# First block of a two-part transformer layer on eight cores: rows ahead of weights, a first chunk transposed by matmul, another unit order, and another placement of shares

## The diff under test

The first block's rows get four load buffers and four buffers of normalized rows, in the `xT` buffer that the first block doesn't use; all its loads run on that ring. The two small tables are loaded after the fourth row tile. The weight queue waits for the second row tile, and from its third weight on for the transfer two ahead of it. VectorE takes the statistics of a tile before it normalizes the one before, and only the first eight tiles go ahead of the units; the rest go one per unit. The first chunk is transposed by TensorE, as a matmul against an identity matrix into PSUM, and ScalarE copies it into `xT`; later chunks go by DMA as before. The first block runs its channel tiles 0 to 3 together, chunk by chunk, and the other twelve with the chunk innermost. `PLACE` now gives shares 5, 2, 6, 3, 7, 1, 4, 0 to cores 0 to 7. Left out of the diff are semaphores, the waits for the two small tables that move to their users, and counts that follow.

```diff
@@ -43,7 +43,8 @@
     ((4, 3, 3),),
 )
 MAX_OWN = 24 * 128
-PLACE = (0, 1, 6, 7, 2, 3, 4, 5)
+PLACE = (5, 2, 6, 3, 7, 1, 4, 0)
+EARLY = 8
 
 
 class Plan:
...
@@ -64,8 +65,9 @@
                       for i in range(self.npre + 1)]
         self.nu = self.unit0[-1]
         self.npc = self.nu // NCT
-        self.units = [(b, ct, h) for b in range(self.npre) for ct in range(NCT)
-                      for h in range(len(self.blocks[b]))]
+        self.t1 = self.tile0[1]
+        self.units = [(b, ct, h) for b in range(self.npre)
+                      for ct, h in self.unit_order(b)]
         self.ounit0 = [sum(NCT * len(b) for b in own[:i]) for i in range(self.nown + 1)]
         self.nou = self.ounit0[-1]
         self.ounits = [(o, ct, h) for o in range(self.nown) for ct in range(NCT)
...
@@ -80,6 +82,43 @@
         self.z0 = [sum(2 * (31 + n) for n in self.ntl[:c]) for c in range(self.nch + 1)]
         self.second_ln = self.tile0[nb - 1] if self.nown == 2 else self.ntiles
 
+    def unit_order(self, b):
+
+        n = len(self.blocks[b])
+        lead = 4 if b == 0 else 0
+        return ([(ct, h) for h in range(n) for ct in range(lead)]
+                + [(ct, h) for ct in range(lead, NCT) for h in range(n)])
+
+    def early(self):
+
+        return min(EARLY, self.t1) if self.npre else self.t1
+
+    def ln_tile(self, m, step):
+
+        b, ct, h = self.units[m]
+        r = m - self.unit0[b]
+        if b == 0:
+            if self.early() + r < self.t1:
+                return self.early() + r
+            r -= 4 * len(self.blocks[0])
+            if r < 0 or r % 3 != step:
+                return None
+            j = r // 3
+        else:
+            if h != step:
+                return None
+            j = ct
+        return self.tile0[b + 1] + j if j < sum(self.blocks[b + 1]) else None
+
+    def ring(self, L):
+
+        return 0 if L < self.t1 else 2 if L >= self.second_ln else 1
+
+    def ring_prev(self, L):
+
+        prev = L - 4 if L < self.t1 else L - 2
+        return prev if prev >= 0 and self.ring(prev) == self.ring(L) else None
+
     def block_of_tile(self, L):
         b = 0
         while L >= self.tile0[b + 1]:
...
@@ -88,9 +127,12 @@
 
     def xt_count(self, j, L):
 
-        return (L - j) // 4 + 1 if L >= j else 0
+
+        return sum(1 for k in range(self.blocks[0][0], L + 1) if k % 4 == j)
 
     def units_done(self, b, ct):
+        if b == 0 and ct < 4:
+            return 4 * (len(self.blocks[0]) - 1) + ct + 1
         return self.unit0[b] + len(self.blocks[b]) * (ct + 1)
 
     def ounits_done(self, o, ct):
...
@@ -228,6 +274,10 @@
                for i in range(2)]
         xnb2 = [at(f"xnbs{i}", XT1 + 49152 + 4096 * i, [128, D], BF16)
                 for i in range(2)]
+        xs = [[at(f"xs{f}_{i}", (XT0, XT1)[1 - f] + 8192 * i, [128, D], F32)
+               for i in range(4)] for f in range(2)]
+        xns = [[at(f"xns{f}_{i}", (XT0, XT1)[1 - f] + 32768 + 4096 * i, [128, D],
+                   BF16) for i in range(4)] for f in range(2)]
         r2b = [at(f"r2b{i}", EVR + 2048 * i, [128, 512], F32) for i in range(4)]
         phb = [at(f"phb{i}", EVR + 8192 + 2048 * i, [128, 512], F32)
                for i in range(4)]
...
@@ -320,29 +372,33 @@
             return t[:, first * 2048:(first + n) * 2048].rearrange(
                 "p (dc t) -> p dc t", t=n * 128)
 
+        def xrow(P, L):
+            return (xs[P.buf[0]][L % 4], xb[L % 2], xb2[L % 2])[P.ring(L)]
+
+        def xnrow(P, L):
+            return (xns[P.buf[0]][L % 4], xnb[L % 2], xnb2[L % 2])[P.ring(L)]
+
         def sync_program(e, P):
-            e.dma_start(out=sg_sb[:, :], in_=sg_in).then_inc(s_const, 16)
-            e.dma_start(out=su_sb[:, :], in_=su_in).then_inc(s_const, 16)
-
-            def xrow(L):
-                return xb[L % 2] if L < P.second_ln else xb2[L % 2]
-
             def transpose_x(L):
                 b, tt = P.block_of_tile(L)
                 h = 0
                 while tt >= P.chunk_tile[b][h + 1]:
                     h += 1
-                e.wait_ge(s_ln, 3 * (L + 1))
+                e.wait_ge(s_xn, L + 1)
                 if b >= 2 and tt == 0:
                     e.wait_ge(s_vmm, P.unit0[b - 1])
-                if L >= 4:
-                    e.wait_ge(s_xT[L % 4], 16 * (L // 4))
+                if b == 1 and tt == 0:
+                    e.wait_ge(s_tmm, P.blocks[0][0])
+                    for k in range(4):
+                        e.wait_ge(s_xT[k], 16 * P.xt_count(k, P.t1 - 1))
+                had = P.xt_count(L % 4, L - 1)
+                if had:
+                    e.wait_ge(s_xT[L % 4], 16 * had)
                 j = tt - P.chunk_tile[b][h]
                 e.dma_start_transpose(
                     chunk_view(xT[P.buf[b]], P.chunk_tile[b][h],
                                P.blocks[b][h])[:, :, j * 128:(j + 1) * 128],
-                    (xnb if L < P.second_ln else xnb2)[L % 2][:, :]
-                ).then_inc(s_xT[L % 4], 16)
+                    xnrow(P, L)[:, :]).then_inc(s_xT[L % 4], 16)
 
             def store_oT(g):
                 o, ct = divmod(g, NCT)
...
@@ -353,16 +409,29 @@
                             in_=ob[g % 2][:, 0:t1 - t0]
                             ).then_inc(s_obst[g % 2], 16)
 
-            stored = 0
-            for L in range(P.ntiles):
-                if L >= 2:
-                    e.wait_ge(s_ln, 3 * (L - 1))
+            def load_x(L):
+                prev = P.ring_prev(L)
+                if prev is not None:
+                    e.wait_ge(s_xn, prev + 1)
                 if L == P.second_ln and P.nu:
                     e.wait_ge(s_vmm, P.nu)
-                e.dma_start(out=xrow(L)[:, :],
+                e.dma_start(out=xrow(P, L)[:, :],
                             in_=x_in[L * 128:(L + 1) * 128, :]
-                            ).then_inc(s_xld[L % 2], 16)
-                if L >= 1:
+                            ).then_inc(s_xld[L % 4], 16)
+
+            for L in range(P.t1):
+                load_x(L)
+                if L == 3:
+                    e.dma_start(out=sg_sb[:, :], in_=sg_in).then_inc(s_const, 16)
+                    e.dma_start(out=su_sb[:, :], in_=su_in).then_inc(s_const, 16)
+                if L - 3 >= P.blocks[0][0]:
+                    transpose_x(L - 3)
+            for L in range(P.t1 - 3, P.t1):
+                transpose_x(L)
+            stored = 0
+            for L in range(P.t1, P.ntiles):
+                load_x(L)
+                if L > P.t1:
                     transpose_x(L - 1)
                 if L > P.second_ln:
                     store_oT(stored)
...
@@ -449,6 +518,20 @@
                 last = P.tile0[b] + P.chunk_tile[b][h + 1] - 1
                 for j in range(4):
                     e.wait_ge(s_xT[j], 16 * P.xt_count(j, last))
+
+            e.wait_ge(s_ident, 2)
+            for L in range(P.blocks[0][0]):
+                e.wait_ge(s_xn, L + 1)
+                if L >= 2:
+                    e.wait_ge(s_tev, 4 * (L - 1))
+                for dc in range(16):
+                    mm = e.matmul(
+                        psA[4 * (L % 2) + dc // 4][:, (dc % 4) * 128:
+                                                   (dc % 4 + 1) * 128],
+                        xnrow(P, L)[:, dc * 128:(dc + 1) * 128], ident[:, :],
+                        start=True, stop=True)
+                mm.then_inc(s_tmm, 1)
+            e.wait_ge(s_tev, 4 * P.blocks[0][0])
 
             for m, (b, ct, h) in enumerate(P.units):
                 w = (b * NCT + ct) * 2
...
@@ -600,11 +685,24 @@
                 count[s] = n + 2
 
             def x_rstd(L):
-                e.wait_ge(s_ln, 3 * L + 2)
+                e.wait_ge(s_ln, 2 * L + 2)
+                if L >= 2:
+                    e.wait_ge(s_xn, L - 1)
                 rstd(lmv[L % 2], lrs[L % 2], s_rs)
 
-            for L in range(P.tile0[1]):
+            def evict_x(L):
+                e.wait_ge(s_tmm, L + 1)
+                for k in range(4):
+                    e.activation(
+                        chunk_view(xT[P.buf[0]], 0, P.blocks[0][0])[
+                            :, 4 * k:4 * k + 4, L * 128:(L + 1) * 128],
+                        psA[4 * (L % 2) + k][:, :].rearrange("p (c t) -> p c t", t=128),
+                        AF.Copy, bias=0.0, scale=1.0).then_inc(s_tev, 1)
+
+            for L in range(P.early()):
                 x_rstd(L)
+                if 1 <= L <= P.blocks[0][0]:
+                    evict_x(L - 1)
             for m, (b, ct, h) in enumerate(P.units):
                 n = P.blocks[b][h] * 128
                 e.wait_ge(s_kmm, m + 1)
...
@@ -615,8 +713,9 @@
                 e.wait_ge(s_act, 2 * m + 1)
                 e.activation(r2b[m % 4][:, 0:n], r2b[m % 4][:, 0:n], AF.Exp,
                              scale=-1.0).then_inc(s_act, 1)
-                if h == 1 and ct < sum(P.blocks[b + 1]):
-                    x_rstd(P.tile0[b + 1] + ct)
+                L = P.ln_tile(m, 1)
```

(56 more changed lines are left out.)

## What the kernel has to compute

```python
def reference(x, W_qkv, W_out, w_gate, w_up, w_down, s_gate, s_up, s_down):
    # x: (1, 16384, 2048) float32
    # W_qkv: (6144, 2048), W_out: (2048, 2048) float32
    # w_gate, w_up: (2048, 8192) int8; w_down: (8192, 2048) int8
    def attn(x):                                # 16 heads of 128
        q, k, v = split(x @ W_qkv.T, 3)
        q = elu(q) + 1;  k = elu(k) + 1
        kv_cumsum = cumsum(k * v, axis=rows)    # elementwise, no matmul
        k_cumsum = cumsum(k, axis=rows)
        out = q * kv_cumsum / (q * k_cumsum + 1e-9)
        return out @ W_out.T * 128 ** -0.5
    def ffn(x):
        gate = silu((x @ w_gate) * s_gate)
        up = (x @ w_up) * s_up
        return ((gate * up) @ w_down) * s_down
    x = x + layernorm(attn(layernorm(x)))
    return x + layernorm(ffn(layernorm(x)))
```

## The kernel as it stood

| | us |
|---|---|
| measured, median of 3 runs | 5710.39 |
| lowest and highest | 5703.51, 5716.67 |
| profiled execution, own time | 5717.77 |
| its span (core 7, the slowest) | 5716.2 |
| PE busy in the span | 5499.4 (96%) |
| DVE, ACT, POOL busy | 1713.7 (30%), 926.0 (16%), 405.6 (7%) |

### One profiled run, no edit

How to read it: one execution, slowest core, us unless ns; L and a number is a source line. 1 busy time by engine, 2 the same in 40 slices (tenths; PEclk the granted TensorE clock), 3 DMA queues, 4 the chain that set the end, 5 groups by cost and what they waited for, 6 DMA issues and landing times.

```text
span 5716.2 us, 69777 instructions; the slowest of 8 cores (5484.7 to 5716.2 us)
## 1 busy us (share of the span) xinstructions
PE 5499.4 (96%) x27712; PEld 2714.6 (47%) x27712; DVE 1713.7 (30%) x3235; ACT 926.0 (16%) x1775; POOL 405.6 (7%) x772
## 2 busy tenths in 40 slices
PE   1899999999999999999999999999999999999997
PEld 0444444444444444444555544444455545645553
DVE  4333333333333333332566663110021011101101
ACT  0111111111111111111333311110011001101100
POOL 0000000000000000000000000001100110111011
PEclk8999999999999999999999999999999999999998
DMA  8534444433444344453344264435455665556555
GB/s 191 124 93 92 93 96 102 98 92 92 92 97 102 86 98 106 87 106 67 65 86 79 50 218 171 157 147 166 162 219 216 212 220 218 207 188 225 220 193 184
DMA packets 394641, 788.40 MB, mean 138 GB/s; under 512 B 265136, under 2 KB 272816, under 8 KB 341040
## 3 DMA queue, kind: packets, MB, share of 16 engines
q0 software_dynamic: 110592, 536.92, 32.1%
q1 hardware_dynamic: 283696, 246.70, 15.6%
HBM read 616.73 MB, written 36.80 MB: 114 GB/s over the span
## 4 chain that ended last, share of the span: by engine, by line
PE 93%; DMA 4%; DVE 1%; issue 1%; SPq 1%; ACT 0%; POOL 0%; DVEq 0%; ACTq 0%; POOLq 0%
PE psA L464 23%; PE psA L472 23%; PE psz L578 12%; PE ps_gu L545 12%; PE ps_gu L552 12%; PE psB L495 9%; PE psO L524 3%; DMA wub<-wu_t 2%; DMA xb<-x_all 1%; SPq L341 0%; DVE lst L698 0%; DMA yrb<-y_st 0%; DVE xnb L703 0%; DMA ocT<-oT_st 0%; DMA sdb<-sd_b 0%
## 5 line engine op out<-in xcount | busy, mean ns | idle before, releaser
L464 PE MATMUL psA<-xT,wt 128*128 128x512 bf16 (+1 forms) x6144 | 1370.4, 376 | 130.6 <-DMA xT<-xnb 130.6
L472 PE MATMUL psA<-xT,wt 128*128 128x512 bf16 (+1 forms) x6144 | 1361.4, 375 | 0.0
L464 PEld LDWEIGHTS psA<-xT,wt 128*128 128x128 bf16 x6144 | 602.8, 98 | 835.8 <-issue 144.1
L472 PEld LDWEIGHTS psA<-xT,wt 128*128 128x128 bf16 x6144 | 601.2, 98 | 697.6
L545 PE MATMUL ps_gu<-ynT,wgb 128*128 128x384 bf16 (+1 forms) x4096 | 770.6, 342 | 40.8 <-DMA wub<-wu_t 28.0
L552 PE MATMUL ps_gu<-ynT,wub 128*128 128x384 bf16 (+1 forms) x4096 | 762.1, 339 | 0.0
L578 PE MATMUL psz<-wdb,fuse 128*128 128x512 bf16 x3328 | 720.1, 379 | 1.7 <-DMA wdb<-wd_t 1.1
L730 DVE SCALAR_TENSOR_TENSOR phb<-psA,r2b 128x512 f32<-128x512 f32 (+1 forms) x384 | 261.4, 681 | 1191.7 <-ACT r2b L616 1191.7
L545 PEld LDWEIGHTS ps_gu<-ynT,wgb 128*128 128x128 bf16 x4096 | 402.6, 98 | 368.8 <-issue 54.6
L613 ACT ACTIVATE r2b<-psA 128x512 f32<-128x512 f32 (+1 forms) x384 | 226.2, 589 | 2044.6 <-PE psA L464 2044.6
L552 PEld LDWEIGHTS ps_gu<-ynT,wub 128*128 128x128 bf16 x4096 | 400.8, 98 | 319.7 <-issue 0.2
(11 more groups left out here) (55 smaller groups left out, 1599.9 us busy)
## 6 DMA issues: line engine op xcount, KB each, us to landing
wgb<-wg_t POOLq DMA_DIRECT2D x128, 1024.0 KB, 5.3
wub<-wu_t POOLq DMA_DIRECT2D x128, 1024.0 KB, 7.3
wdb<-wd_t POOLq DMA_DIRECT2D x256, 512.0 KB, 3.5
wt<-wqkv_t POOLq DMA_DIRECT2D x240, 512.0 KB, 7.2
xb<-x_all SPq DMA_DIRECT2D x107, 1024.0 KB, 5.9
xrb<-x_all SPq DMA_DIRECT2D x13, 1024.0 KB, 6.6
y_st<-yb SPq DMA_DIRECT2D x13, 1024.0 KB, 3.9
yrb<-y_st SPq DMA_DIRECT2D x13, 1024.0 KB, 7.3
```

What stands on the lines that cost most here:

```text
L464: mm = e.matmul(psA[2 * (m % 4)][:, 0:n], wt[w % NRING][:, dc * 128:(dc + 1) * 128], xT[P.buf[b]][:, x0 + dc * n:x0 + (dc + 1) * n], start ...
L472: mm = e.matmul(psA[2 * (m % 4) + 1][:, 0:n], wt[(w + 1) % NRING][:, dc * 128:(dc + 1) * 128], xT[P.buf[b]][:, x0 + dc * n:x0 + (dc + 1) * n],
```

## Timing with the edit

Faster: a run takes 1.1% less time than it did.

The changed kernel took 5647.33 us against 5713.53 us of the kernel before beside it: 0.9885 of its time, 95% interval 0.9861 to 0.9908.

What follows compares the result with a forecast made beforehand. TensorE, busy for 96% of the span, bounds the kernel; less idle time in the first 200 us saves core 4's share (5698.3 us) about 45 us: 5653 us in the profile, some 5650 measured, range 5622 to 5678.

Steps and rivals of the forecast that it cites:

- Idle time: TensorE's waits in the first 200 us: falls from 131 to about 69 us on a core like core 7.
- The later two waits: TensorE's waits for transposed rows after the second chunk, in the first block: both vanish.
- The second chunk: First block: waits for 16 MB, 69 us after 20 us; transposes near 98 us against 81 us, 17 us idle.
- The start of the first matmul: First block: 6 MB in some 26 us from about 20 us, plus about 6 us: near 52 us, 25 us earlier.
- The matmul transposes: First chunk of the first block, transposed by TensorE: cost under 5 us.
- The placement: Heavy shares move to cores whose transfers start faster: core 0 moved 203 GB/s in its first 50 us, core 7 120.
- Which share ends last: End of the span: core 4's share (5698.3 us) saves only about 45 us and becomes the end, 5653 us in the profile.
- The forecast rival: Eight weights needed before the second chunk, same bytes, new neighbours slow heavy cores' later weight loads: 5725 us; slower 0.02.

## Looking back

### Why the prediction was right, and which steps of it were not

The prediction was a gain of about 62 us, to 5650 us, from less idle TensorE in the first 200 us; measured were 5647.33 us against 5713.53 us beside it, 0.9885 (0.9861 to 0.9908). The total held, and so did the idle time of a core that keeps its place. Part of the agreement is luck: the second chunk came later than forecast on the same core, what an early first matmul is worth was overstated, and how the placement works was missed.

**Main cause.** In the kernel before, TensorE had 7 us of work for each chunk of rows, and the chunks came 27 us apart: on core 7 its groups of matmuls after a wait began at 77.2, 103.9, 131.4 and 158.4 us. With four channel tiles on each chunk it has about 29 us of work per chunk, nearly the rate at which rows arrive. With the old unit order put back (and all 16 row tiles of the first block normalized ahead of it, as that order needs), rows first, matmul transposes and placement kept, the kernel took 0.9936 of the kernel before, where the whole change took 0.9863 to 0.9885, so the order is worth 0.5 to 0.7%, about half of the gain. TensorE started its first unit at 35.6 us in either and then waited 44.5 us for the second chunk, against 5.7 us for it and 5.7 us for weights with the new order, and the prefix of the share with 94 prefix tiles ended 56.8 us later (2704.5 against 2647.7 us): 53.1 us more waiting and 3.8 us more of groups at the slower clock.

**Idle time, predicted 131 to about 69 us on a core like the slowest: right.** With everything changed but the placement, the share with 94 prefix tiles on core 7 waited 71.4 us in its first block: 52.0 us ahead of its first unit, as forecast, and 19.4 us for weights and the second chunk, forecast 17 us. The later two waits vanished as said. On core 1 of the changed kernel the waits sum to 57.3 us, on core 0 to 39.7 us. The books close: on core 0, 90.9 us less waiting than on core 7 before, less 7.5 us for the transposing matmuls, plus 3.7 us from fewer groups at the slower clock, is 87.1 us, and the prefix ended 87.2 us earlier.

**The second chunk, predicted near 98 us: 98.4 us on core 1, but by luck.** The sum began at a first issue at 20 us and took 16 MB at 232 GB/s. On core 1 the first row load was issued at 5.8 us and the core moved 153 GB/s from 50 to 100 us; the two errors cancel. On core 7 with the old placement, where the first issue was at 18.1 us, the second chunk came at 113.35 us, and that core moved 150 GB/s in the same stretch. The sum also mixed two counts: the trace, which gives the 232 GB/s, counts a weight load at 0.5 MB, as bf16, and each transpose at 0.5 MB more.

**The start of the first matmul, predicted 25 us earlier, at 52 us: late on the same core, and its worth overstated.** The idle time ahead of the first unit did fall by 25.2 us on core 7 (77.2 to 52.0), but 7.5 us of transposing matmuls fill part of that, and the first unit began at 59.5 us, 17.7 us earlier. On cores 0 and 1 it began at 35.6 and 46.8 us, 20.6 and 21.3 us earlier than with the new placement alone. But the sum counted 25 us in full, as gained by having rows first. With the weights no longer held back the first unit began 11.4 us later on core 1 and the kernel took 5639.03 us, no more than the changed kernel's 5641.39 and 5636.45 us beside it: later waits shrank by as much. With rows first and matmul transposes but the old unit order, the prefix ended only 12.6 us earlier than with the placement alone. The rows and weights of the first chunks are the same bytes in either order; starting early counts only as far as TensorE has work until the next chunk is there.

**The matmul transposes, predicted to cost under 5 us: right in price, their use was not foreseen.** Sixteen of them took 1.86 us per tile and ScalarE's four copies 2.07 us, and from the last normalized row tile to the first unit it was 4.7 us on core 1. With the first chunk transposed by DMA instead, the first matmul began at 76.8 us on core 1, 29.0 us later, and the kernel took 5657.99 us, 19 us more than the changed kernel beside it. At the end of the prefixes 8.9 to 18.3 us of the delay were left; the 19 us come from the share with 118 prefix tiles, which now ended last in two of three executions. Each transpose held the queue that also issues the row loads for up to 13.3 us on core 1, where a row load between them held it for 0.5 to 1.8 us. The Trainium skill, "Advanced Engine Details and Errata", section "X-Bar Transpose (TRN2)", calls such transposes as fast as regular DMAs; in this start, beside full queues, the trace doesn't bear that out for the queue that issues them. What it shows of the transfers themselves, in the first 100 us of the kernel before, is 4.4 us from issue to landing for 0.5 MB, against 6.2 us for a row load of 1 MB (medians).

**The placement, predicted to help because core 0's transfers start faster (203 GB/s in its first 50 us against 120): the mechanism named was a symptom.** The cores don't begin together: in the changed kernel the first row load is issued at 2.8 us on core 0, about 6 us on cores 1, 2 and 4, about 12 us on 3, 5 and 6, and 18.8 us on core 7. That is the number of else sides on a core's way through the tree that picks its program, none, one, two or three, at 3 to 7 us each. With every branch turned round and nothing else, core 0 began at 18.0 us and core 7 at 2.6 us. The Trainium skill, "Runtime: NRT & Kernel Launch", section "Instruction fetch mechanics", says that a taken branch to a target outside the fetched window waits until the target has been fetched; the order of starts agrees, though no run here looked at the fetches themselves. The same tree takes back some 10 us at the end: from the last store's issue to the end of the core it is 4.2 us on core 7 and 14.4 us on core 0. So the share moved from core 7 to core 0 was 82.3 us ahead at its last matmuls and 69.9 us at its end. The placement alone took 0.9955 of the kernel before (26 us). Beside the new first block it is worth nothing to 11 us (0.9883 without it, 0.9885 and 0.9863 with it, on different chips), which the intervals don't resolve. The traces show why it is so little: by the new placement the prefix of the share with 94 prefix tiles ended 34.9 us earlier, but that of the share with 45, moved from core 4 to core 1, ended 21.3 us later (1315.1 against 1293.8 us; 1311.8 us in a second trace of the changed kernel), and this share now ends last. Both cores issue their first row load at about 6 us, so the tree doesn't explain that loss: core 4 moved 244 GB/s from 50 to 100 us with this share and core 1 153 GB/s. With the old placement, core 1 had moved 161 GB/s with a lighter share. What lies behind that stays open.

**Which share ends last: right.** The share with 45 prefix tiles was forecast to save 45 us and to end at 5653 us; it saved 51.2 us and ended last, at 5647.1 us, 0.8 us after the share with 94. The 45 us were worked out nowhere, so their size tests no step. Left on core 4, that share ended earlier, at 5616.2 us in the profile and at 5629.5 and 5642.4 us in two other executions, and the share with 94 prefix tiles ended last. So the move to core 1, which the prediction took for help, has a part in its being the last.

**The slower clock after a wait** was left out of the sum, and it is nearly nothing of the gain. After each wait a group of 16 matmuls took 5.6 to 6.0 us on core 7 before, against 3.62 us. The granted clock was 0.64 from 100 to 150 us on that core, a mix of the levels of 1.2 and 2.4 GHz; in the changed kernel it was 0.92 or more on every core in that stretch, but 0.84 on core 1 from 50 to 100 us, and four groups there, each after a wait, still took 5.1 to 6.5 us. From the starts of the groups, the slower ones cost 9.0 us on core 7 before and 5.3 us on core 0 now for the share with 94 prefix tiles, and 9.3 and 8.5 us for the share with 45: 3.7 and 0.8 us less.

**The forecast rival**, that new neighbours slow the later weight loads of the heavy cores, didn't come: waits for gate and up weights were 32.8 us on the last core, against 39.3 us for the same share before, and 25.1 against 28.0 us for the share with 94 prefix tiles.

### What to carry to other kernels

At a start that is bound by loads, don't ask when the first matmul can begin, but how much work TensorE has for each piece that arrives: order the loops so that one arrived chunk of rows meets several weights, and keep the old order once everything is there. Keep transfers that hold their issuing queue, as transposes did here, out of the queue that feeds the start. Where a tree of branches gives each core its program, read each core's first issue and its time after the last store from the trace, and place the heaviest shares by both, not by the start alone. Then check every heavy share on its new core: here one lost 21.3 us while another gained 34.9 us.

### What was not expected of the hardware

- A core's way through the tree of branches costs up to 16 us at the start (first issue at 2.8 us with no else side, 18.8 us with three) and returns about 10 us at the end (14.4 against 4.2 us after the last store's issue). Both turn round with the branches.
- From 50 to 100 us the DMA engines of core 1 were busy for more than their whole share (1.17) while they moved 153 GB/s, where core 0 moved 240 GB/s at 1.11. In that profile cores 1, 3 and 5 moved 151 to 160 GB/s and the other five 213 to 258 GB/s; with the old placement cores 1, 3, 5 and 7 moved 150 to 161 GB/s and the other four 181 to 244, so it goes with the core more than with its share; with the weights not held back core 1 moved 260 GB/s at 1.02. What held them was not tried.
- A first matmul 11 us later can cost nothing: with the weights not held back, core 1 did 194 matmuls from 50 to 100 us at full clock, against 134 at 0.83 in the changed kernel beside it, and the whole took the same time.
